# A second copy of the meta columns between the first two tiles, and queries projected over 256 own columns in two pieces

### Which function is being tuned?

```python
x = x + _layernorm(_L0_attn_ref(_layernorm(x), Wq, bq, Wkv, bkv, Wo, bo))
x = x + _layernorm(_L0_ffn_ref(_layernorm(x), gate_w, wd, bd, wu, bu, ws_d, bs_d, ws_u, bs_u))

# attention: 16 heads of 32, 4 key/value heads, chunks of 128 queries
q = apply_rope((x @ Wq + bq) as heads, pos)
k, v = (x @ Wkv + bkv) as heads; k = apply_rope(k, pos)
for each chunk of 128 queries from qs:
    ls = max(16, qs - 127)
    keys and values = rows 0..15 (the meta rows) and rows ls..qs+127
    allowed = causal & (key >= query - 127 | key is meta)
    y = softmax(where(allowed, q k^T / sqrt(32), -inf)) v
attention = y @ Wo + bo
# experts: 8 of width 128, two chosen for each row, and one shared
```

### What does the change do?

The third of the three copies of the meta columns stays where it is, the second moves from column 336 to column 272, between the first tile's two blocks and the second tile's. Each tile's 128 own columns are now contiguous, and two tiles of a group lie 144 columns apart. The queries are projected over the 256 own columns of two tiles as one matmul operand in two pieces, instead of over a run of 272 columns that holds a meta copy. The split of the meta columns writes the first two copies; GpSimd makes the third by two copies in slot 3, and the third projection of keys waits for them. The query rotation works on two pieces of 128 columns. The tables in SBUF are padded so that the two-piece views fit.

```diff
@@ -39,17 +39,17 @@
 HALF = P // 2
 BLOCKS = OWN // HALF
-META_AT = [128, 336, 544]
-META_STRIDE = META_AT[1] - META_AT[0]
-BLOCK_AT = [144, 208, 272, 352, 416, 480, 560, 624]
+META_AT = [128, 272, 544]
+BLOCK_AT = [144, 208, 288, 352, 416, 480, 560, 624]
 WIDTH = 688
-WIDE = META_AT[0] + len(META_AT) * META_STRIDE
+TILE_STRIDE = BLOCK_AT[2] - BLOCK_AT[0]
+WIDE = WIDTH + META
 WINDOW = META + 3 * HALF
 REST = WINDOW - P
-WINDOW_AT = [0, 64, 128, 208, 272, 336, 416, 480]
+WINDOW_AT = [0, 64, 144, 208, 272, 352, 416, 480]
 GROUPS = [slice(0, 416), slice(416, WIDTH)]
-Q_GROUPS = [slice(144, 416), slice(416, WIDTH)]
-QCOLS = 272
+Q_AT = [BLOCK_AT[0], BLOCK_AT[4]]
+QCOLS = 2 * P
 HALO, META_SET = 0, 2
...
@@ -175,8 +175,8 @@
         w_raw = sa("w_raw", [P, PARTS, KC, P])
         w_hi, w_lo = sa("w_hi", [P, PARTS, KC, P], F32R), sa("w_lo", [P, PARTS, KC, P], F32R)
         xT_hi, xT_lo = sa("xT_hi", [P, KC, WIDE], F32R), sa("xT_lo", [P, KC, WIDE], F32R)
-        cs = [sa(f"cs_sb{n}", [P, 2, cols.stop - cols.start]) for n, cols in enumerate(GROUPS)]
-        k_rows, k_swap = sa("k_rows", [P, QCOLS]), sa("k_swap", [P, QCOLS])
+        cs = [sa(f"cs_sb{n}", [P, 2, cols.stop - cols.start + META]) for n, cols in enumerate(GROUPS)]
+        k_rows, k_swap = (sa(n, [P, K_COLS[2].stop - K_COLS[2].start]) for n in ("k_rows", "k_swap"))
         q_rows, q_swap = sa("q_rows", [P, 2, QCOLS]), sa("q_swap", [P, 2, QCOLS])
         x_meta = sa("x_meta_sb", [META, E])
         xn = sa("xn", [P, 2, E])
...
@@ -316,24 +316,24 @@
             bank = psum_of(("xT", n))
             if n == META_SET:
-                return bank[:, 0:KC * META].rearrange("p (c m) -> p c m", c=KC).unsqueeze(2).to_broadcast([P, KC, len(META_AT), META])
-            turned = bank[:, :].rearrange("p (c n) -> p c n", c=KC)
-            return turned.rearrange("p c (h n) -> p c h n", h=2) if n == SET_OF[1] else turned
+                return bank[:, 0:KC * META].rearrange("p (c m) -> p c m", c=KC).unsqueeze(2).to_broadcast([P, KC, 2, META])
+            return bank[:, :].rearrange("p (c n) -> p c n", c=KC)
+
+        def tile_pairs(table, at):
+
+            return table[..., at:at + 2 * TILE_STRIDE].rearrange("p c (i n) -> p c i n", i=2)
         def xT_place(xT, n):
             if n == META_SET:
-                return xT[:, :, META_AT[0]:WIDE].rearrange("p c (i n) -> p c i n", i=len(META_AT))[:, :, :, 0:META]
+                return tile_pairs(xT, META_AT[0])[:, :, :, 0:META]
             if n == HALO:
                 return xT[:, :, 0:P]
             t = SET_OF.index(n)
-            at, gap = BLOCK_AT[2 * t], BLOCK_AT[2 * t + 1] - BLOCK_AT[2 * t]
-            if gap == HALF:
-                return xT[:, :, at:at + P]
-            return xT[:, :, at:at + 2 * gap].rearrange("p c (h n) -> p c h n", h=2)[:, :, :, 0:HALF]
+            return xT[:, :, BLOCK_AT[2 * t]:BLOCK_AT[2 * t] + P]
         def q_place(n):
-            return qT[:, n % REP, n // REP, :]
+            return qT[:, n % REP, n // REP, :].rearrange("p (i n) -> p i n", i=2)
         N_SMALL = 2
         HALVES = [slice(0, REP // 2), slice(REP // 2, REP)]
...
@@ -362,7 +362,7 @@
             load("w_v", w_raw[:, V_PART, :, :], ld_w[V_PART])
             load("xb", x_all[:, 3:5, :], ld_xb)
             load("mask_1", mask_sb[:, 1:TILES, :], ld_mask[1])
-            load("cs1", cs[1][:, :, :], ld_cs1)
+            load("cs1", cs[1][:, :, 0:GROUPS[1].stop - GROUPS[1].start], ld_cs1)
             load("wo", wo_raw[:, :, :], ld_wo)
             sp.dma_start(b_out[:, :], ins["L0_attn_bo"].partition_broadcast(P)).then_inc(ld_bo, 16)
             load("gate", gate_raw[:, :, :], ld_gate)
...
@@ -410,29 +410,42 @@
                     last = nc.tensor.transpose(bank[:, c * rows:(c + 1) * rows], xn_rows(n)[:, c * P:(c + 1) * P], ident[0:rows, 0:rows])
                 last.then_inc(t_full, 1)
-            def projection(use, m, cols, newest):
-
-                bank, n = take(*use), cols.stop - cols.start
+            def columns(cols):
+
+                return lambda xT, c: xT[:, c, cols]
+
+            def own_columns(group):
+
+                return lambda xT, c: tile_pairs(xT, Q_AT[group])[:, c, :, 0:P]
+
+            def projection(use, m, moving, n, newest):
+
+                bank = take(*use)
+                rows = bank[:, 0:n] if use[0] not in ("q", "q_first") else bank[:, 0:n].rearrange("p (i n) -> p i n", i=2)
                 pe.wait_ge(xTh_ready, newest + 1)
                 pe.wait_ge(w_hi_ready, SPLIT_ORDER.index(m) + 1)
                 for c in range(KC):
-                    nc.tensor.matmul(bank[:, 0:n], w_hi[:, m, c, :], xT_hi[:, c, cols], start=(c == 0), stop=False)
+                    nc.tensor.matmul(rows, w_hi[:, m, c, :], moving(xT_hi, c), start=(c == 0), stop=False)
                 pe.wait_ge(w_lo_ready[m], 1)
                 for c in range(KC):
-                    nc.tensor.matmul(bank[:, 0:n], w_lo[:, m, c, :], xT_hi[:, c, cols], start=False, stop=False)
+                    nc.tensor.matmul(rows, w_lo[:, m, c, :], moving(xT_hi, c), start=False, stop=False)
                 wait_emptied(pe, ("xT", newest))
                 for c in range(KC):
-                    last = nc.tensor.matmul(bank[:, 0:n], w_hi[:, m, c, :], xT_lo[:, c, cols], start=False, stop=(c == KC - 1))
+                    last = nc.tensor.matmul(rows, w_hi[:, m, c, :], moving(xT_lo, c), start=False, stop=(c == KC - 1))
                 last.then_inc(t_full, 1)
             def keys(part):
-                projection(("k", part), K_PART, K_COLS[part], K_SETS[part])
+                cols = K_COLS[part]
+                if part == 2:
+                    pe.wait_ge(meta_copied, 2)
+                projection(("k", part), K_PART, columns(cols), cols.stop - cols.start, K_SETS[part])
             def value_rows(group):
-                projection(("vT", group), V_PART, GROUPS[group], GROUP_SETS[group])
+                cols = GROUPS[group]
+                projection(("vT", group), V_PART, columns(cols), cols.stop - cols.start, GROUP_SETS[group])
             def queries(n):
-                projection(("q", n) if n else ("q_first", 0), Q_PART + n % REP, Q_GROUPS[n // REP], GROUP_SETS[n // REP])
+                projection(("q", n) if n else ("q_first", 0), Q_PART + n % REP, own_columns(n // REP), QCOLS, GROUP_SETS[n // REP])
             def value_transposes(half):
                 wait_emptied(pe, ("vT", half))
...
@@ -464,7 +477,7 @@
                     head = slice(g * HD, (g + 1) * HD)
                     for h in range(2):
                         b = 2 * t + h
-                        at = BLOCK_AT[b] - Q_GROUPS[group].start
+                        at = b % 4 * HALF
                         last = nc.tensor.matmul(s_bank[g][h * HALF:(h + 1) * HALF, 0:WINDOW], qT[head, r, group, at:at + HALF],
                                                 kT[head, WINDOW_AT[b]:WINDOW_AT[b] + WINDOW], start=True, stop=True,
                                                 tile_position=(g * HD, h * HALF))
...
@@ -953,15 +966,22 @@
             def rope_keys():
                 pool.wait_ge(k_moved, 1)
                 pool.wait_ge(ld_cs1, 16)
-                rope(kT[:, K_COLS[2]], k_rows[:, :], k_swap[:, :], cs[1][:, 0, :], cs[1][:, 1, :], k_swapped, 1, k_roped[2])
+                rope(kT[:, K_COLS[2]], k_rows[:, :], k_swap[:, :], cs[1][:, 0, 0:K_COLS[2].stop - K_COLS[2].start], cs[1][:, 1, 0:K_COLS[2].stop - K_COLS[2].start], k_swapped, 1, k_roped[2])
             def rope_queries(n):
                 group = n // REP
-                cols = slice(Q_GROUPS[group].start - GROUPS[group].start, Q_GROUPS[group].stop - GROUPS[group].start)
+                table = tile_pairs(cs[group], Q_AT[group] - GROUPS[group].start)[:, :, :, 0:P]
+                rows, swap = (q[:, n % 2, :].rearrange("p (i n) -> p i n", i=2) for q in (q_rows, q_swap))
                 wait_emptied(pool, ("q", n))
                 for loaded in ([ld_cs1] if group else ld_cs0):
                     pool.wait_ge(loaded, 16)
-                rope(q_place(n), q_rows[:, n % 2, :], q_swap[:, n % 2, :], cs[group][:, 0, cols], cs[group][:, 1, cols], q_swapped, n, q_roped)
+                rope(q_place(n), rows, swap, table[:, 0], table[:, 1], q_swapped, n, q_roped)
+
+            def copy_meta():
+
+                wait_emptied(pool, ("xT", META_SET))
+                for xT in (xT_hi, xT_lo):
+                    nc.gpsimd.tensor_copy(xT[:, :, META_AT[2]:META_AT[2] + META], xT[:, :, META_AT[0]:META_AT[0] + META]).then_inc(meta_copied, 1)
             def y_low(t):
                 pool.wait_ge(yh_ready, t + 1)
...
@@ -993,6 +1013,8 @@
                 if c == 2:
                     rsqrt_in(4)
                     rsqrt_in(5)
+                if c == 3:
+                    copy_meta()
                 if c == 4:
                     pool.wait_ge(xn_ready[SET_OF[-1]], 1)
                     wo_low(0)
...
@@ -1107,9 +1129,8 @@
```

(9 more changed lines are left out.)

### What did one profiled run look like?

The page is one execution under the profiler, slowest core; times in us unless marked ns, Lnnn a source line. Parts: engine busy times, 40 slices in busy tenths (PEclk is TensorE's granted clock), DMA queues, the critical chain, the costliest instruction groups (busy, mean ns, idle before and its releaser), DMA issues.

```text
span 157.2 us, 3194 instructions; the slowest of 8 cores (154.6 to 157.2 us)
## 1 busy us (share of the span) xinstructions
PE 143.5 (91%) x1146; PEld 116.1 (74%) x1146; DVE 105.3 (67%) x335; ACT 89.1 (57%) x237; POOL 66.7 (42%) x75
## 2 busy tenths in 40 slices
PE   6985998988999999999999999899999999999960
PEld 5764986755787777885666789799998888887840
DVE  1857579986872898568898579727854313458593
ACT  3247275798982786885898462024875235555141
POOL 0345876705646656710164156310572030551152
PEclk9999699999999999999999999999999999999997
DMA  4899960000000000069990000240000000000033
GB/s 139 130 285 317 327 201 2 0 6 0 0 4 0 0 0 8 0 211 258 295 415 32 0 4 0 67 133 6 0 0 0 0 0 0 4 0 0 0 131 136
DMA packets 4767, 12.24 MB, mean 78 GB/s; under 512 B 1024, under 2 KB 2048, under 8 KB 4368
## 3 DMA queue, kind: packets, MB, share of 16 engines
q1 hardware_dynamic: 4608, 11.51, 23.9%
q0 software_dynamic: 144, 0.52, 1.1%
HBM read 10.99 MB, written 1.05 MB: 77 GB/s over the span
## 4 chain that ended last, share of the span: by engine, by line
PE 68%; DVE 12%; ACT 6%; DMA 5%; issue 3%; POOL 2%; SPq 1%; POOLq 1%; DVEq 0%; ACTq 0%
PE t_bank L631 10%; PE s_bank L607 9%; DMA x_all<-early 5%; PE y_bank L506 5%; PE s_bank L468 5%; PE t_bank L607 5%; ACT probs L753 4%; PE t_bank L477 4%; PE t_bank L481 3%; PE t_bank L419 3%; PE y_bank L516 3%; PE y_bank L631 3%; PE t_bank L422 2%; PE t_bank L425 2%; PE y_bank L519 2%
## 5 line engine op out<-in xcount | busy, mean ns | idle before, releaser
L753 ACT ACTIVATE probs<-s_bank,neg_max 128x208 f32<-128x208 f32 x64 | 27.3, 440 | 13.4 <-DVE neg_max L1141 9.8
L1141 DVE CUSTOM_DVE_ANT_0 s_bank<-s_bank,mask_sb 128x208 f32<-128x208 f32 x64 | 22.0, 406 | 4.9 <-PE s_bank L468 4.9
L1030 POOL TENSOR_TENSOR wu_lo<-wu_raw,wu_hi 128x512 fp32r<-128x512 f32 x8 | 10.3, 1292 | 26.2 <-ACT wu_hi L704 17.2
L468 PE MATMUL s_bank<-kT,qT 32*64 32x208 f32 x256 | 12.8, 360 | 2.3 <-ACT probs L753 1.6
L753 ACT ACTIVATION_READ_ACCUMULATOR probs<-s_bank,neg_max 128x1 f32 x64 | 13.5, 211 | 0.0
L607 PE MATMUL s_bank<-x2T_hi,wd_hi 128*128 128x256 f32 (+1 forms) x36 | 11.7, 326 | 0.0
L1343 DVE TENSOR_TENSOR h_sb<-g_sb,s_bank 128x512 f32<-128x512 f32 x8 | 5.4, 684 | 9.4 <-PE s_bank L624 9.4
L607 PE MATMUL s_bank<-x2T_lo,wd_hi 128*128 128x256 f32 (+1 forms) x36 | 11.5, 319 | 0.0
L607 PE MATMUL s_bank<-x2T_hi,wd_lo 128*128 128x256 f32 (+1 forms) x36 | 11.5, 318 | 0.0
L1132 DVE COPY pT_rest<-t_bank 80x512 f32<-80x512 f32 x16 | 10.7, 671 | 0.3 <-PE t_bank L481 0.3
L477 PE MATMUL t_bank<-ident_sb,probs 128*128 128x128 f32 x64 | 10.5, 286 | 0.3 <-ACT probs L753 0.3
(11 more groups left out here) (202 smaller groups left out, 407.7 us busy)
## 6 DMA issues: line engine op xcount, KB each, us to landing
wd_raw<-wd SPq DMA_DIRECT2D x1, 2304.0 KB, 12.9
wu_raw<-wu SPq DMA_DIRECT2D x1, 2304.0 KB, 17.9
w_raw<-early SPq DMA_DIRECT2D x6, 256.0 KB, 7.7
wo_raw_sb<-early SPq DMA_DIRECT2D x1, 1024.0 KB, 11.1
x_all<-early SPq DMA_DIRECT2D x3, 256.0 KB, 3.4
out_rows<-x_all SPq DMA_DIRECT2D x3, 256.0 KB, 2.1
cs_sb<-early SPq DMA_DIRECT2D x2, 272.0 KB, 8.4
x_all<-early SPq DMA_DIRECT2D x1, 512.0 KB, 8.7
```

The source lines that it names most:

```text
L468: last = nc.tensor.matmul(s_bank[g][h * HALF:(h + 1) * HALF, 0:WINDOW], qT[head, r, group, at:at + HALF], kT[head, WINDOW_AT[b]:WINDOW_AT[ ...
L753: nc.scalar.activation(probs[:, c % 2, g, :], s_bank[g][:, 0:WINDOW], ACT.Exp, bias=neg_max[:, c % 2, g:g + 1], scale=-1.0, accum_out=row_ ...
L1030: nc.gpsimd.tensor_tensor(wu_lo[:, e % BUFS, :], wu_raw[:, e, :], wu_hi[:, e % BUFS, :].bitcast(F32), ALU.subtract).then_inc(wu_lo_ready, 1)
L1141: nc.vector.tensor_tensor_reduce(out=s_bank[g][:, 0:WINDOW], in0=s_bank[g][:, 0:WINDOW], in1=mask_sb[:, c // REP, :], scale=-SCALE, scalar ...
```

### How fast was the old version?

| | |
|---|---|
| time, median of 3 runs | 159.59 us (158.03 to 173.55) |
| the profiled execution | 158.97 us, span of its slowest core 157.2 us |
| spans of the eight cores | 154.6 to 157.2 us |
| TensorE matmul busy | 143.5 us, 91% of the span |
| VectorE, ScalarE, GpSimd busy | 105.3, 89.1, 66.7 us |
| chain that ended last, by engine | TensorE 68%, VectorE 12%, ScalarE 6%, DMA 5% |
| chain, query, key and value projections L419, L422, L425 into t_bank | 3%, 2%, 2% |

### Faster or slower?

New time over old: 0.996, so close to no change.

The kernel takes 157.04 us after the change (median of 13 runs, 156.70 to 157.32) and 157.67 us before it (13 runs): a ratio of 0.996, 95% interval 0.9942 to 0.9979, or 0.63 us less. Disturbed runs, of which the longest time of the table before is one, are left out of that comparison.

A forecast was written before the change was run, and what follows sets the result against it. TensorE was taken to hold the chain in the attention stage; savings there and on VectorE and GpSimd sum to about 0.8 us, half to two thirds reaching the end: from about 158.8 to 158.3 us, range 156.8 to 160.1 us.

The forecast's parts named there:

- about half to two thirds of 0.8 us: Whole kernel: savings sum to about 0.8 us, of which half to two thirds were expected to reach the end.
- A projection of twelve matmuls at full clock gains 0.06 us: TensorE, attention stage: 256 columns at 122 ns against 272 at 127 ns; about 0.06 us per projection, 0.35 us for six.
- Another 0.26 us from the first two projections: TensorE, granted clock about 0.6: columns count in full, 0.16 us for the first query projection, some 0.1 us for the next.
- The meta split, perhaps 0.06 us: Split of the meta rows: two copies instead of three save perhaps 0.06 us of a 0.36 us subtraction on the chain.
- GpSimd: 45 ns a step: GpSimd's rotary steps: each loses about 45 ns of 773 ns, but only one query waits visibly, about 0.1 us.
- VectorE's first rotation, 0.06 us: VectorE's first query rotation loses 16 of 144 columns, about 0.06 us.
- GpSimd's two added copies cost nothing on the chain: Two small copies on GpSimd fall in a slot where it waits for something else: nothing on the chain.
- Part of the sum only lengthens waits for the exponentials: Attention stage: part of the 0.8 us only lengthens waits for ScalarE's exponentials, so half to two thirds reaches the end.
- The way to the other side: Two-piece rows stream slower, or low clock lasts another 4 us, costing about 1.6 us: 160.4 us; over 2% slower 0.03.

### Why was the prediction right, and which of its steps missed?

The main cause of the measured gain is that TensorE streams 256 columns in place of 272 in the query projections. With these 16 columns put back alone, the stretch from the first query matmul to a core's last matmul went from 135.10 to 135.41 us, of 135.64 before the change: 0.31 of the 0.54 us. The kernel then took 0.9993 of the time before (0.9978 to 1.0007), where the whole change gives 0.996.

- **Forecast: about half to two thirds of 0.8 us, some 0.5 us less, and a change within 2%.** Measured: 0.63 us less in the time (ratio 0.996, 0.9942 to 0.9979), 0.54 us in the traces. The forecast time of 158.3 us lay 1.3 us above the measured 157.04. Of that, 1.1 us come from the start of the count: 158.8 us lies between the two lowest of three runs, and the kernel before takes 157.67 us over 13 runs.
- **A projection of twelve matmuls at full clock gains 0.06 us, not the sixteenth that the columns promise.** This step missed: the term was too small. The fifth projection holds TensorE for 1.51 us in place of 1.60, 0.09 us less, which is what 16 of 272 columns are of 1.60 us. The 122 ns for 256 columns were an average over 36 matmuls of the expert stage, 4.41 us in all. The first of them holds TensorE for 0.21 us (104.38 to 104.59 us on core 4), the others for 120 ns each. The projections' four matmuls behind such a start take 0.47 us, 118 ns each, against 125 to 127 (0.50 to 0.51 us). The Trainium skill's page TensorE: Matmul & The Clock Gate, in "Wait — 56ns, not 53.3ns?", gives a warm matmul N / 2.4 GHz and about 2.5 ns from start to start; by that, an estimate, 272 columns take 116 ns and 256 take 109. The trace's two values are some 10 ns higher, and their difference, 7 to 9 ns, agrees with the page's 7.
- **Another 0.26 us from the first two projections, which run at a granted clock of about 0.6.** This step failed. The low clock was that of one core in one execution: 0.57 between 15 and 19 us on core 0, 1.00 on the other seven, and 1.00 on all eight cores after. On a core at full clock the shorter matmuls of these two projections bring 0.03 us to the first scores, since the first scores wait for VectorE's rotation of the first queries (on core 4 after the change it ends at 18.11 us, they start at 18.21), which needs the first projection alone. Of that projection only the last four matmuls count, which wait for a subtraction of VectorE until they start.
- **The meta split, perhaps 0.06 us.** Right in size: with three copies again the stretch is 0.06 us longer. It shows as a wait of the first projection for VectorE, 0.27 us against 0.21.
- **GpSimd: 45 ns a step, but only one wait of about 0.1 us that counts.** Right in size, not in place. A step lost 33 ns of 773, and with the rotations over 272 columns again the stretch is 0.09 us longer. TensorE's wait for GpSimd ahead of the scores behind the fourth query projection grew from 0.44 to 0.52 us, but the wait for the exponentials behind it shrank from 0.43 to 0.35. The 0.09 us are spread over later pieces in amounts of 0.01 to 0.03, and what causes them stays open.
- **VectorE's first rotation, 0.06 us.** Left open: it takes 1.33 us in place of 1.39 for the second tile, and with the matmuls, the later rotations and the meta split undone 0.04 us of the gain stay, but this part was not run alone.
- **GpSimd's two added copies cost nothing on the chain.** The trace bears this out: the second copy ends at 30.26 us on core 4, and the third projection of keys, which needs it, starts at 40.66 us without a wait. No run took the copies out.
- **Part of the sum only lengthens waits for the exponentials.** Right in part: eight projections are shorter by 8 x 0.09 = 0.7 us, and 0.31 us of it reach the end. At the sixth and seventh nothing is left; ahead of the scores behind the sixth the wait for the exponentials grew from 0.24 to 0.32 us when only the matmuls were shortened. The rest is lost to rotations: VectorE's ahead of the first scores (0.03 us left of two projections) and GpSimd's behind the fourth, where the wait grew from 0.31 to 0.44 us. The share of half to two thirds was taken from no row.
- **The way to the other side: two-piece rows slower to stream, or the low clock for longer.** Neither came: two pieces of 128 take 118 ns a matmul, less than the run of 272 and no more than the 120 ns of 256 columns in one run in the expert stage, and the granted clock between 15 and 19 us is 1.00 on all eight cores.

So the total was close partly by luck. Two errors partly cancelled, a term of 0.26 us that only one core could have had and a gain of a third too little in each projection at full clock, and the share that was to reach the end was a guess.

### What carries over to other kernels?

Take a duration from the stage and the neighbours in which the shorter instruction will run; the 122 ns held the longer first matmul of a run of 36, the others took 120 and the projections' 118, and of a gain of 7 to 9 ns these few ns are half. Look at the other cores before a clock of the slowest core enters a sum. Where several engines share a stage, count the columns saved only where the next work waits for the shortened engine: here 0.31 of 0.7 us.

### What did the runs show that was not expected?

The stretch from the first query matmul to the last matmul agrees to 0.06 to 0.17 us over the cores of each traced execution (core 0 of the kernel before left out), while the place where it starts, set by the loads, moves by more than 1 us between cores (13.33 to 14.73 us after the change). A part worth 0.06 us, the third meta copy, showed that way in one execution each of two kernels, and the wait that it lengthens is seen beside it; the interval of the times was about 0.4 us wide. A difference of that size without such a wait, as the 0.09 us of the rotations, is weaker evidence.

On core 0 of the kernel before, with the granted clock at 0.57, the first piece of that stretch took 4.78 us in place of 3.86, 0.9 us longer, more than the whole change brings.
